# Where the tiles of a two-layer graph network stand in on-chip memory: small tiles moved, two pads dropped, the second layer's row tiles grouped by row

## The chip, the cores and the metric

One core of a Trainium2 chip runs the whole program. The metric is device time in microseconds (us) from launch to end, the median over several executions. Below, PE is the matrix engine (TensorE; PEld is its loading of weights), DVE is VectorE, ACT is ScalarE, POOL is GpSimd and SP is SyncE, which here only issues transfers.

## The reference

Two graph layers run one after the other on 10,000 nodes with 512 features and 2,500 edges of three types. Each normalizes, rectifies, applies the layer and adds the result to its input.

```python
h = jnp.maximum(_layernorm(x, axis=-1), 0.0)
x = x + _L0_gnn_ref(h, edge_index, edge_type_3, ...)
h = jnp.maximum(_layernorm(x, axis=-1), 0.0)
x = x + _L1_gnn_ref(h, edge_index, ...)
...
out = x @ W_self + b_self                      # layer 0
for r in range(3):
    agg = segment_sum(x[src] * (edge_type == r), dst)
    out = out + relu((x + agg) @ W1[r] + b1[r]) @ W2[r] + b2[r]
...
# layer 1: edges and self loops weighted by rsqrt(degree), then two products
agg = segment_sum((embedding @ W_gcn)[src] * norm, dst) + b_gcn
return agg @ W_dense + b_dense
```

## The kernel before

The nodes are worked on in 20 blocks of 512 (the last has 272). Every float32 product is made of three passes over operands split into a high and a low part, so `split_product` (lines 282 to 284) issues three matmuls per 128 x 128 weights and 512 columns.

Edges are sorted beforehand into 60 groups, one for each block and edge type, of up to 64 edges. For a group, an indirect transfer issued by POOL gathers the source rows into a tile `x` of 128 partitions. DVE writes `select`, a 128 x 512 matrix of ones and zeros that says which row goes to which node of the block. ACT normalizes and rectifies `x` into `y`, and copies `y` into `xr`, whose partitions from 64 on DVE replaces by the low part of the same rows. PE then multiplies: `xr` (128 columns at a time) is the loaded operand and `select` the streamed one, four matmuls for a group (line 1160 in layer 0, line 1294 in layer 1), and the sums land in PSUM.

Layer 0 has one set of these tiles, `rows0` (`x`, `xr`, `select`, `small`; `y` is `x` itself). Layer 1 has six sets in turn, `rows1_0` to `rows1_5`, three for blocks of even number and three for odd ones, and a seventh for groups of over 64 edges, which these edges don't have.

All of this is hand-placed. `sb(name, shape, type, list)` allocates the next stretch of each partition's memory on a stack, rounded up to 32 bytes; a `with ExitStack()` that closes gives its stretch back, so that what follows lies over it. Tiles of layer 1 (`layer1`) lie over tiles of layer 0 (`layer0`), and first-stage tiles lie over those used later. Order of the work is not set by this: each engine's instruction list is written by hand in the blocks for SP, POOL, ACT, DVE and PE, and semaphores named in the code connect them.

The places follow from the sizes, and for the program before they are these. Each tile that PE reads at full width (`ws`, `w1`, `w2`, `h`, the `g`, `u` and `hid` tiles, `rows0`'s `xr` and `select`, and layer 1's seven `xr` and seven `select`) starts at a byte address that is a multiple of 64. Two unused tiles, `line_rest0` (64 bytes) and `line_rest2` (160 bytes), stand between others. Layer 1's `x` tiles are 2064 bytes wide and so take 2080; those of sets 0, 2, 4 start at a multiple of 64, those of sets 1, 3, 5 start 32 bytes past one, and all `y` tiles start 32 bytes past one. `h` begins at 139392, `rows0.x` at 213120 and `res0` at 219328.

Of the kernel before, what the change touches and what calls it, by code (L numbers as in the profile page):

```python
# [6 lines left out]
def build_program(nc, x, src, dst, edge_type, w_self, b_self, w1, b1, w2, b2, w_gcn, b_gcn, w_dense, b_dense, out):  # L7
# [13 lines left out]
    F32, F32R, BF16, I32 = mybir.dt.float32, mybir.dt.float32r, mybir.dt.bfloat16, mybir.dt.int32  # L21
    ALU, ACT, AX = mybir.AluOpType, mybir.ActivationFunctionType, mybir.AxisListType

    N, D = x.shape
    E = src.shape[0]
    R = w1.shape[0]
    P, J = 128, 4
    BN = P * J
    NB = -(-N // BN)
    LAST = N - (NB - 1) * BN  # L30
    TAIL = [min(P, LAST - j) for j in range(0, LAST, P)]
    KC = D // 128
    W = NB * R
    EP = 125
    EJ = E // EP
    SLOTS = 64
    MAXR = -(-E // SLOTS)
    XW = D + 4
# [33 lines left out]
    with ExitStack() as ctx:  # L72
        def sb(name, shape, dt=F32, into=ctx):
            return into.enter_context(nc.sbuf_tensor(name, shape, dt))
# [4 lines left out]
        def low_in_place(name, shape, into=ctx):  # L79

            with ExitStack() as at:
                whole = sb(name + "_whole", shape, F32, at)
            return whole, sb(name + "_lo", shape, F32R, into)
# [9 lines left out]
        slots = sb("slots_sb", [128, 2, W], I32)  # L93
        slot_src, slot_col = slots[:, 0, :], slots[:, 1, :].bitcast(F32)
        rounds_sb = sb("rounds_sb", [128, 1], I32)
        top, bg_col = sb("top", [128, 2], F32), sb("bg_col", [128, KC], F32)
        index, entry0 = sb("index0", [128, 1], I32), sb("more0_entry", [128, 2], I32)


        prt, qidx = (sb(n, [EP, EJ], F32) for n in ("prt", "qidx"))  # L100
        sb("line_rest0", [128, 16], F32)

        RES, TURN, TILES = 4, 4, 2 * R
        layer1 = ExitStack()
        with layer1:
            res1 = [sb(f"res1_{i}", [P, J, XW], F32, layer1) for i in (2, 3, 1, 0)]
            res1 = [res1[3], res1[2], res1[0], res1[1]]
            def tiles_of(n, k, dt):
                return [sb(f"rows1_{i}_{n}", [128, k], dt, layer1) for i in range(TILES + 1)]

            xr1, select1 = tiles_of("xr", D, F32R), tiles_of("select", BN, F32R)
            tiles1 = list(zip(tiles_of("x", XW, F32), tiles_of("y", D, F32), xr1, select1))
            index1 = [sb(f"index1_{i}", [128, 1], I32, layer1) for i in range(TILES)]
            entry1 = sb("more1_entry", [128, 2], I32, layer1)

        layer0 = ExitStack()
# [17 lines left out]
            ones, b1_rows = sb("ones", [R + 1, 128], F32, at), sb("b1_rows", [STEPS, 128], F32, at)  # L134
        w2_hi = sb("w2_hi", [128, R * KC, D], F32R, layer0)
        (w1_whole, w1_lo), (w2_whole, w2_lo) = (low_in_place(n, [128, R * KC, D], layer0) for n in ("w1", "w2"))
        rank = sb("rank", [EP, EJ], F32, layer0)
        sb("line_rest2", [128, 40], F32, layer0)
        h = sb("h0", [P, J, D], F32, layer0)
        x_in, tail_in = sem("x_in"), sem("tail_in")  # L140

# [211 lines left out]
            return engine.value_load(rounds_sb[0:1, 0:1], min_val=0, max_val=MAXR - 1)  # L353


        weights = [(w_self, ws_whole[:, :, :], ws_hi[:, :, :], ws_lo[:, :, :])]
        for r in range(R):
            at = slice(r * KC, (r + 1) * KC)
# [29 lines left out]
            act.activation(hi, whole, ACT.Copy).then_inc(w_high, 1)  # L388

        with layer0:  # L390
            def half(n):
                return sb(n, [128, KC, BN], F32R, layer0)

# [2 lines left out]
            with ExitStack() as at:  # L396
                ranks = sb("ranks", [EP, W, EJ], F32, at)
            g0, g1 = ((half(f"g_hi{i}"), half(f"g_lo{i}")) for i in range(2))
            g_hi, g_lo = zip(g0, g1, g0)
            ht = sb("ht0", [128, KC, BN], F32, layer0)  # L400
# [4 lines left out]
            with ExitStack() as at:  # L405
                dense_hi, (dense_whole, dense_lo) = (
                    sb("dense_hi", [128, KC, D], F32R, at), low_in_place("dense", [128, KC, D], at))
            u1 = half("u_hi1"), half("u_lo1")
            hid_hi = [sb(f"hid_hi{i}", [128, BN], F32R, layer0) for i in range(2)]
            hid_lo = [sb(f"hid_lo{i}", [128, BN], F32R, layer0) for i in range(2)]  # L410
            with ExitStack() as at:
                sb("before_xr", [128, D + 8], F32, at)
                srcf, dstf, typef, blk, col, bucket = (
                    sb(n, [EP, EJ], F32, at) for n in ("srcf", "dstf", "typef", "blk", "col", "bucket"))
                ints, iota_w = sb("ints", [EP, 3, EJ], I32, at), sb("iota_w", [EP, W], F32, at)
                bg_rows = sb("bg_rows", [KC, 128], F32, at)
            rows = Rows("rows0", layer0, True)
            with ExitStack() as at:
                gcn_t = sb("gcn_t", [128, KC, D], F32, at)
            res = sb("res0", [P, J, XW], F32, layer0)  # L420
            nodes, outs = Nodes("nodes0", layer0, 0), Nodes("outs0", layer0, 1)
            with ExitStack() as at:
                iota_p, iota_q = (sb(n, [EP, k], F32, at) for n, k in (("iota_p", P), ("iota_q", NB * J)))
            root, y2, deg = (sb(n, [P, NB * J], F32, layer0) for n in ("root", "y2", "deg"))
            more = Rounds("more0", layer0, x, Rows("more_rows0", layer0, True, rows), entry0)
            out_bank = [layer0.enter_context(nc.psum_tensor(f"out_bank{j}", [128, 512], F32)) for j in range(J)]
            hid_bank = [layer0.enter_context(nc.psum_tensor(f"hid_bank{i}", [128, 512], F32)) for i in range(2)]
            sum_bank = [layer0.enter_context(nc.psum_tensor(f"sum_bank{i}", [128, 512], F32)) for i in range(2)]
# [41 lines left out]
            with nc.Block() as block:  # L470
# [201 lines left out]
                def _(act):  # L672
# [6 lines left out]
                    def transposed_first(half):  # L679
                        for c in (2 * half, 2 * half + 1):  # L680
                            act.wait_ge(t_done, half + 1)
                            act.activation(ht[:, c, :], u_bank[c][:, 0:BN], ACT.Copy).then_inc(t_copied, 1)
                        for c in (2 * half, 2 * half + 1):
                            act.wait_ge(t_copied, 2 * half + 2)
                            act.activation(g_hi[1][:, c, :], ht[:, c, :], ACT.Copy).then_inc(self_high, 1)
# [736 lines left out]
```

## Time and profile before

| | before |
|---|---|
| median of 3 runs | 1945.86 us (1945.7 to 1947.45) |
| the profiled execution: time | 1945.86 us |
| the profiled execution: span from first to last instruction | 1944.4 us |
| PE busy | 1908.4 us, 8592 matmuls |
| DVE busy | 1412.5 us |
| ACT busy | 834.9 us |
| POOL busy | 356.6 us |
| bytes moved by transfers | 137.36 MB |

The span and the time of the same execution differ by 1.5 us, which lies outside the instructions. Busy shares are averages: layer 0 runs until about 1620 us, and layer 1 fills the rest. A matmul's recorded duration runs to its modelled end and overlaps the next one, so the pace of PE is read from start to start.

### The profile page before, as it was taken

The page shows a single profiled execution, that of the slowest core. Times are in us where ns is not written, and L with a number is a line of the kernel's source. Part 1 is how long each engine was busy: PE and PEld are TensorE (multiplying, and loading weights), DVE is VectorE, ACT ScalarE, POOL GpSimd, SP SyncE. Part 2 cuts the span into 40 slices and gives each one's busy share as a digit, 9 for nine tenths or more (in the row PEclk, how much of TensorE's full clock was granted, in tenths as well). Part 3 has the DMA queues.
Part 4 walks back from the last instruction along what each step waited for, and adds up shares of the span by engine and source line. Part 5 has one row for each costly group of instructions (what it writes and reads, how often), then busy time and mean ns, then how long its engine had stood idle before and what let it go on. Part 6 is the DMA issues. An engine that isn't in the chain of part 4 may idle for free.

```text
span 1944.4 us, 26704 instructions
## 1 busy us (share of the span) xinstructions
PE 1908.4 (98%) x8592; PEld 1576.0 (81%) x8592; DVE 1412.5 (73%) x2771; ACT 834.9 (43%) x1408; POOL 356.6 (18%) x385
## 2 busy tenths in 40 slices
PE   7899999999999999999999999999999998999999
PEld 5678888888888888888888888888888886888887
DVE  7786677776767767667777676686766766788886
ACT  4434343343443434434334344343443445555553
POOL 1101101011010110110101101011011013755552
PEclk9999999999999999999999999999999999999999
DMA  5302202012022020120201202102011023455553
GB/s 181 117 8 70 73 7 73 34 41 72 7 74 69 12 74 9 66 71 8 73 34 42 74 7 73 70 9 74 15 62 63 5 81 127 148 181 172 166 166 117
DMA packets 67830, 137.36 MB, mean 71 GB/s; under 512 B 7227, under 2 KB 7243, under 8 KB 67424
## 3 DMA queue, kind: packets, MB, share of 16 engines
q1 hardware_dynamic: 58038, 115.34, 16.7%
q0 software_dynamic: 9600, 20.59, 3.8%
q14 instruction: 128, 1.05, 0.2%
q8 instruction: 22, 0.36, 0.1%
q10 hardware_dynamic: 42, 0.02, 0.0%
HBM read 104.76 MB, written 42.17 MB: 76 GB/s over the span
## 4 chain that ended last, share of the span: by engine, by line
PE 93%; DVE 4%; ACT 1%; issue 1%; DMA 0%; POOL 0%; SPq 0%; DVEq 0%; POOLq 0%; ACTq 0%
PE out_bank L282 18%; PE out_bank L284 18%; PE out_bank L283 18%; PE hid_bank L282 11%; PE hid_bank L283 10%; PE hid_bank L284 10%; PE sum_bank L1160 3%; PE sum_bank L1294 1%; PE hid_bank L1294 1%; PE sum_bank L1287 1%; PE hid_bank L1287 1%; DVE w_lo L383 1%; DVE ht L869 1%; PE out_bank L1323 1%; DVE hid_lo L901 0%
## 5 line engine op out<-in xcount | busy, mean ns | idle before, releaser
L282 PE MATMUL out_bank<-w_hi,hid_hi 128*128 128x512 f32 x936 | 365.8, 391 | 7.2 <-DVE hid_lo L901 5.0
L282 PE MATMUL hid_bank<-g_hi,w_hi 128*128 128x512 f32 (+1 forms) x960 | 369.9, 385 | 1.9 <-issue 0.6
L901 DVE TENSOR_TENSOR hid_lo<-hid_bank,hid_hi 128x512 fp32r<-128x512 f32 x236 | 162.9, 690 | 287.0 <-ACT hid_hi L708 231.5
L283 PE MATMUL hid_bank<-g_lo,w_hi 128*128 128x512 f32 (+1 forms) x960 | 369.5, 385 | 0.0
L284 PE MATMUL hid_bank<-g_hi,w_lo 128*128 128x512 f32 (+1 forms) x960 | 369.4, 385 | 0.0
L283 PE MATMUL out_bank<-w_lo,hid_hi 128*128 128x512 f32 x936 | 364.4, 389 | 0.0
L284 PE MATMUL out_bank<-w_hi,hid_lo 128*128 128x512 f32 x936 | 364.4, 389 | 0.0
L704 ACT ACTIVATE hid_bank<-hid_bank,b_col 128x512 f32<-128x512 f32 x240 | 157.3, 655 | 236.1 <-PE hid_bank L284 236.1
L592 POOL COPY index<-slots_sb 128x1 int32 (+1 forms) x60 | 11.3, 188 | 1300.0 <-DVE rows_xr L191 1271.4
L698 ACT ACTIVATE g_hi<-sum_bank 128x512 fp32r<-128x512 f32 x240 | 141.3, 600 | 239.8 <-DVE sum_bank L888 239.8
L869 DVE STREAM_TRANSPOSE ht<-h 32x512 f32<-32x512 f32 x304 | 213.5, 702 | 4.5
L282 PEld LDWEIGHTS out_bank<-w_hi,hid_hi 128*128 128x128 f32 x936 | 175.7, 188 | 48.5 <-DVE hid_lo L901 7.9
L282 PEld LDWEIGHTS hid_bank<-g_hi,w_hi 128*128 128x128 f32 x960 | 180.8, 188 | 39.3 <-issue 1.5
L283 PEld LDWEIGHTS hid_bank<-g_lo,w_hi 128*128 128x128 f32 x960 | 180.8, 188 | 36.0
L284 PEld LDWEIGHTS hid_bank<-g_hi,w_lo 128*128 128x128 f32 x960 | 180.8, 188 | 35.8
L284 PEld LDWEIGHTS out_bank<-w_hi,hid_lo 128*128 128x128 f32 x936 | 175.7, 188 | 36.9
L283 PEld LDWEIGHTS out_bank<-w_lo,hid_hi 128*128 128x128 f32 x936 | 175.8, 188 | 35.4
L282 PE MATMUL out_bank<-ws_hi,g_hi 128*128 128x512 f32 x476 | 187.1, 393 | 3.3 <-DVE g_lo L1010 2.6
L283 PE MATMUL out_bank<-ws_lo,g_hi 128*128 128x512 f32 x476 | 186.8, 392 | 0.0
L284 PE MATMUL out_bank<-ws_hi,g_lo 128*128 128x512 f32 x476 | 186.7, 392 | 0.0
L888 DVE TENSOR_TENSOR sum_bank<-sum_bank,ht 128x512 f32<-128x512 f32 x240 | 155.3, 693 | 26.7 <-PE sum_bank L1160 26.7
L893 DVE TENSOR_TENSOR g_lo<-sum_bank,g_hi 128x512 fp32r<-128x512 f32 x240 | 154.6, 686 | 7.1
(203 smaller groups left out, 2630.6 us busy)
## 6 DMA issues: line engine op xcount, KB each, us to landing
mid<-res SPq DMA_DIRECT2D x19, 1032.0 KB, 4.6
res<-mid SPq DMA_DIRECT2D x19, 1032.0 KB, 6.0
h<-in_x SPq DMA_DIRECT2D x19, 1024.0 KB, 7.3
res<-in_x SPq DMA_DIRECT2D x19, 1024.0 KB, 5.2
out<-res SPq DMA_DIRECT2D x19, 1024.0 KB, 4.7
w_whole<-in_L_gnn_W SPq DMA_DIRECT2D x6, 1024.0 KB, 14.1
dense_first<-in_L_gnn_W_dense SPq DMA_DIRECT2D x1, 1024.0 KB, 7.7
ws_whole<-in_L_gnn_W_self SPq DMA_DIRECT2D x1, 1024.0 KB, 9.8
```

Of the source, the lines that this page charges most:

```text
L282: pe.matmul(bank, s_hi, m_hi, start=start, stop=False)
L283: pe.matmul(bank, s_hi, m_lo, start=False, stop=False)
L284: return pe.matmul(bank, s_lo, m_hi, start=False, stop=stop)
L698: act.activation(g_hi[r][:, c, :], sum_bank[c % 2][:, 0:BN], ACT.Copy).then_inc(g_high, 1)
L704: act.activation(z, z, ACT.Relu, bias=b1_col[:, s:s + 1]).then_inc(z_relued, 1)
L869: step = dve.transpose(ht[32 * q:32 * q + 32, :, :].rearrange("p c (j a i) -> p j c a i", j=J, i=32)[:, :, :, a, :], h[32 * a:32 * a + 32, ...
L888: dve.tensor_tensor(bank, bank, ht[:, c, :], ALU.add).then_inc(agg_added, 1)
L893: dve.tensor_tensor(g_lo[r][:, c, :], sum_bank[c % 2][:, 0:BN], g_hi[r][:, c, :].bitcast(F32), ALU.subtract).then_inc(g_ready, 1)
L901: dve.tensor_tensor(lo, hid_bank[s % 2][:, 0:BN], hi.bitcast(F32), ALU.subtract)\
L1160: mm = pe.matmul(sum_bank[c % 2][:, 0:BN], rows.xr[:, c * 128:(c + 1) * 128], rows.select[:, :], start=True, stop=True)
L1287: mm = pe.matmul(u_bank[c][:, j * P:(j + 1) * P], h[:, j, c * 128:(c + 1) * 128], ident[:, :], start=(j == 0), stop=False, is_transpose=True)
L1294: mm = pe.matmul(u_bank[c][:, 0:cols], tile.xr[:, c * 128:(c + 1) * 128], tile.select[:, 0:cols], start=False, stop=(r == R - 1))
```

## The change

No instruction, wait or transfer is added or removed; tiles get other places.

- `top`, `bg_col`, `index0`, `prt`, `qidx` and the two pads leave the stretch ahead of the layers, which ends at 40448 and no longer at 40832. The weights of layer 0 and `res1` of layer 1 move down by 384 bytes.
- `nodes0`, `prt`, `qidx`, `rank`, `root`, `y2`, `deg`, `top` and `bg_col` now follow `h`, then come `gcn_t` and `res0` (which used to be near the end), then the `g`, `ht`, `u` and `hid` tiles.
- `index0` (4 bytes, rounded to 32) stands right ahead of `rows0`. `rows0.x`, `.xr` and `.select` begin at 222368, 224416 and 226464, each 32 bytes past a multiple of 64.
- Layer 1's tiles were seven `xr`, seven `select`, seven `x`, seven `y`. They are now grouped by set, `x`, `y`, `xr`, `select` for each, 8224 bytes a set from 73664 on. The `y`, `xr` and `select` of sets 0, 2, 4 start 32 bytes past a multiple of 64, those of sets 1, 3, 5 at a multiple. The `x` tiles keep what they had.
- `more0_entry` is allocated by the helper and not passed in.

Every other tile that PE reads at full width still starts at a multiple of 64.

```diff
-        top, bg_col = sb("top", [128, 2], F32), sb("bg_col", [128, KC], F32)
-        index, entry0 = sb("index0", [128, 1], I32), sb("more0_entry", [128, 2], I32)
-
-
-        prt, qidx = (sb(n, [EP, EJ], F32) for n in ("prt", "qidx"))
-        sb("line_rest0", [128, 16], F32)
...
-            def tiles_of(n, k, dt):
-                return [sb(f"rows1_{i}_{n}", [128, k], dt, layer1) for i in range(TILES + 1)]
-
-            xr1, select1 = tiles_of("xr", D, F32R), tiles_of("select", BN, F32R)
-            tiles1 = list(zip(tiles_of("x", XW, F32), tiles_of("y", D, F32), xr1, select1))
             index1 = [sb(f"index1_{i}", [128, 1], I32, layer1) for i in range(TILES)]
+            tiles1 = [[sb(f"rows1_{i}_{n}", [128, k], dt, layer1)
+                       for n, k, dt in (("x", XW, F32), ("y", D, F32), ("xr", D, F32R), ("select", BN, F32R))]
+                      for i in range(TILES + 1)]
...
-        rank = sb("rank", [EP, EJ], F32, layer0)
-        sb("line_rest2", [128, 40], F32, layer0)
         h = sb("h0", [P, J, D], F32, layer0)
...
+        nodes = Nodes("nodes0", layer0, 0)
+        prt, qidx, rank = (sb(n, [EP, EJ], F32, layer0) for n in ("prt", "qidx", "rank"))
+        with ExitStack() as at:
+            iota_p, iota_q = (sb(n, [EP, k], F32, at) for n, k in (("iota_p", P), ("iota_q", NB * J)))
+        root, y2, deg = (sb(n, [P, NB * J], F32, layer0) for n in ("root", "y2", "deg"))
+        top = sb("top", [128, 2], F32, layer0)
+        bg_col = sb("bg_col", [128, KC], F32, layer0)
...
+            with ExitStack() as at:
+                gcn_t = sb("gcn_t", [128, KC, D], F32, at)
+            res = sb("res0", [P, J, XW], F32, layer0)
...
+            index = sb("index0", [128, 1], I32, layer0)
...
             rows = Rows("rows0", layer0, True)
-            with ExitStack() as at:
-                gcn_t = sb("gcn_t", [128, KC, D], F32, at)
-            res = sb("res0", [P, J, XW], F32, layer0)
-            nodes, outs = Nodes("nodes0", layer0, 0), Nodes("outs0", layer0, 1)
-            with ExitStack() as at:
-                iota_p, iota_q = (sb(n, [EP, k], F32, at) for n, k in (("iota_p", P), ("iota_q", NB * J)))
-            root, y2, deg = (sb(n, [P, NB * J], F32, layer0) for n in ("root", "y2", "deg"))
-            more = Rounds("more0", layer0, x, Rows("more_rows0", layer0, True, rows), entry0)
+            outs = Nodes("outs0", layer0, 1)
+            more = Rounds("more0", layer0, x, Rows("more_rows0", layer0, True, rows))
```

## Rows read from the trace of the kernel before

**Rows 1.** The page: busy us, share of span, instructions of each engine.

```profile
PE 1908.4 (98%) x8592; PEld 1576.0 (81%) x8592; DVE 1412.5 (73%) x2771; ACT 834.9 (43%) x1408; POOL 356.6 (18%) x385
```

**Rows 2.** The page: the chain that ended last, by engine.

```profile
PE 93%; DVE 4%; ACT 1%; issue 1%; DMA 0%; POOL 0%; SPq 0%; DVEq 0%; POOLq 0%; ACTq 0%
```

**Rows 3.** Busy time by stretch: PE, PEld, DVE, ACT, POOL, granted clock, transfers.

```profile
140.00:1500.00 1360.00, 1360.00 (x5997) 1124.26 (x5997) 970.89 (x2124) 541.93 (x945) 145.31 (x139) 1.00 0.14 48
1640.00:1940.00 300.00, 298.99 (x1471) 252.13 (x1472) 238.34 (x270) 167.95 (x265) 170.09 (x187) 0.99 0.48 157
```

**Rows 4.** Timeline of PE in layer 0: start us, us, instruction (twelve from 706.92 on).

```profile
706.92 0.39 PE L282 MATMUL out_bank<-w_hi,hid_hi 128*128 128x512 f32 x1
...
709.42 0.39 PE L284 MATMUL out_bank<-w_hi,hid_lo 128*128 128x512 f32 x1
709.64 0.62 PE L1160 MATMUL sum_bank<-rows_select,rows_xr 128*128 128x512 f32 x2
710.10 0.39 PE L282 MATMUL hid_bank<-g_hi,w_hi 128*128 128x512 f32 x1
```

**Rows 5.** Lines 1160 and 1294 alone: duration min/median/max ns, count, shapes.

```profile
L1160 PEld LDWEIGHTS sum_bank<-rows_select,rows_xr x240: 187/188/338, 44.2 to 1591.1; 128*128 128x128 f32 x120
L1160 PE MATMUL sum_bank<-rows_select,rows_xr x240: 389/389/794, 44.2 to 1591.3; 128*128 128x512 f32 x120
L1294 PE MATMUL sum_bank<-rows_select,rows_xr x120: 285/389/502, 1634.4 to 1924.6; 128*128 128x512 f32 x114, 128*128 128x272 f32 x6
L1294 PE MATMUL hid_bank<-rows_select,rows_xr x120: 284/389/397, 1635.0 to 1924.9; 128*128 128x512 f32 x114, 128*128 128x272 f32 x6
```

**Rows 6.** Timeline of PE: forty matmuls that stream every twentieth float of `pairs`.

```profile
22.89 10.37 PE L1323 MATMUL out_bank<-pairs,pick 125*128 125x120 f32 x40 [0.99 <-DVE pick L1049]
```

**Rows 7.** Groups by shape: busy us, mean ns of one, idle before them.

```profile
L207 ACT ACTIVATE rows_y<-rows_x 128x512 f32<-128x512 f32 x60 | 48.4, 806 | 0.6 <-DMA rows_x<-mid,index 0.6
L207 ACT ACTIVATE rows_x<-rows_x,rows_small 128x512 f32<-128x512 f32 x60 | 48.4, 806 | 1.1 <-DVE rows_small L186 1.1
L209 ACT ACTIVATE rows_xr<-rows_y 128x512 fp32r<-128x512 f32 x60 | 38.1, 635 | 1.9
L209 ACT ACTIVATE rows_xr<-rows_x 128x512 fp32r<-128x512 f32 x60 | 37.9, 632 | 1.9
L191 DVE TENSOR_TENSOR rows_xr<-rows_y,rows_xr 64x512 fp32r<-64x512 f32 x60 | 92.3, 1538 | 40.0 <-ACT rows_xr L209 39.3
L191 DVE TENSOR_TENSOR rows_xr<-rows_x,rows_xr 64x512 fp32r<-64x512 f32 x60 | 41.4, 690 | 29.1 <-ACT rows_xr L209 28.5
```

**Rows 8.** Waits: who waited for whom, us in total, times, longest.

```profile
POOL index L592 <- DVE rows_xr L191: 1271.4, 59, 32.0
PE sum_bank L1160 <- DVE rows_xr L191: 3.7, 1, 3.7
PE sum_bank L1294 <- DVE rows_xr L191: 1.7, 3, 1.4
PEld sum_bank L1294 <- DVE rows_xr L191: 2.8, 3, 1.6
```

**Rows 9.** The chain that ended last, in order of time: the first gather.

```profile
35.63 3.46 DMA rows_x<-in_x,index
```

**Rows 10.** Timeline of DVE and POOL in layer 1, the same moments.

```profile
1701.85 4.66 DVE L191 TENSOR_TENSOR rows_xr<-rows_y,rows_xr 64x512 fp32r<-64x512 f32 x1 [1.44 <-ACT rows_xr L209]
...
1707.04 0.69 DVE L191 TENSOR_TENSOR rows_xr<-rows_y,rows_xr 64x512 fp32r<-64x512 f32 x1
...
1700.91 5.04 POOL L645 TENSOR_TENSOR res<-res,bias_sb 128x512 f32<-128x512 f32 x4
```

## The prediction

> **What bounds the kernel now.** I read the page's busy times first, then the chain that ended last, then the stretches, and only then single matmuls. PE is busy for 98% of the span [rows 1], and 93% of the chain that set the end is PE [rows 2]. Between 140 and 1500 us, PE is busy for all 1360 us, at a granted clock of 1.00, the 2.4 GHz level; in layer 1, from 1640 us on, it is busy for 298.99 of 300 us [rows 3]. So nothing that runs beside PE can save much, and whatever makes one of PE's own matmuls longer is paid in full. That narrows the question to what the moved places do to PE's reading, and to the few moments at which PE waits.
>
> The pace of PE is uniform. From 706.92 to 709.64 us twelve matmuls start, 2.72 us / 12 = 0.2267 us each, and two of line 1160, which stream `select`, take 0.46 us together, 0.23 each [rows 4]. 512 columns at 2.4 GHz are 0.2133 us; the remaining 13.3 ns are more than the columns need. All streamed and loaded operands there start at a multiple of 64 bytes.
>
> **The change part by part.** Instructions, waits and transfers stay the same in number and order, so each term is a number of instructions times what another start address does to one of them.
>
> Which matmuls get a shifted operand: all 240 of line 1160, since `rows0.xr` and `rows0.select` both move to 32 bytes past a multiple of 64. Of the 240 of line 1294 [rows 5], those on sets 0, 2 and 4: even blocks use sets 0 to 2 (two shifted), odd blocks 3 to 5 (one shifted), so 10 x 2 x 4 + 10 x 1 x 4 = 120. Together 360, 4% of PE's 8592 [rows 1].
>
> What a shift does to the streamed operand, `select`: no float32 matmul of before streams from a place off 64 bytes, so the price is bounded. Below, it is zero: 512 floats are as many bytes wherever they start, and nothing in the rows excludes it. Nor do I see how it could be less than zero, since aligned reads already pace all others. Above, I use the forty matmuls of line 1323, which stream 120 floats that lie 80 bytes apart, so that each is in another place: 10.37 us / 40 is 0.259 us, and with the last one's drain left out about 0.255, hence 2.1 ns per float [rows 6] against 0.44 in a full stream. If a shift made every one of the 32 pieces of 64 bytes in a row of `select` straddle two, and each further piece cost such a jump less one column (2.1 - 0.4 = 1.7 ns), a matmul would take 32 x 1.7 = 54 ns more. Between these ends, the nearest row is the contiguous stream itself: its 13.3 ns over the columns, spread over 32 pieces, are 0.42 ns, one clock, per piece. If a piece that straddles pays this twice, a shifted matmul takes 13.3 ns more. I take this value: 360 x 13.3 ns = 4.8 us. The ends are 0 and 360 x 54 ns = 19.4 us.
>
> The loaded operand, `xr`, shifts with it. A load takes 188 ns [rows 5] and lies under a matmul of 227 ns; it has only 8 pieces of 64 bytes for 128 floats, so at the price above it grows by 3 ns and at the dear end by 14, and still lies under 227. Cost: nothing, and the cover is the matmul before it. If loads grew by over 39 ns, the rest would be paid 360 times.
>
> ACT and DVE on the shifted tiles: layer 1 of before already has all six `y` at 32 bytes past a multiple of 64, and half of its `x`. ACT's copy of `y` takes 635 ns there and 632 in layer 0, where it starts at a multiple; its reading of `x` 806 and 806 [rows 7]. So they get 0 to 3 ns, hidden under PE. DVE's subtraction from `y` takes 690 ns in layer 0 [rows 7] and 0.69 us in layer 1 when nothing is in its way [rows 10]. Zero here too. The writes of `select` and `xr` to shifted places have no such row; a whole repeat, 0.5 to 0.7 us, would lie in a loop that has 1271.4 us of slack in all (POOL's wait before a gather, 59 times, some 21 us each [rows 8]).
>
> The gathers into `rows0.x`, now shifted: 59 of 60 are covered by that same slack, since `rows.ready` releases POOL long before the next set is wanted. The first is on the chain, 3.46 us [rows 9]. Between nothing and a full repeat, 3.5 us, could be added; nearest are the ACT and DVE reads above, which don't change with the place, so I take 0 and keep 3.5 for the range.
>
> Moving `nodes0`, `deg`, `prt`, `res0`, the `g`, `hid` and weight tiles: all that PE reads of them keep multiples of 64, the rest is read by ACT, DVE, POOL and transfers, for which rows 7 show no price. I take 0, and the cover is again PE's full queue.
>
> Sum: the profiled execution took 1945.86 us, the same as the median of the runs, so 1945.9 + 4.8 + 0 = 1950.7 us.
>
> **The rivals.** First, *a shift costs PE nothing* (not slower). For it: the addresses are still multiples of 32 bytes, the pieces that PE really fetches may be smaller than 64, and no pace in the trace depends on where a tile lies. Against it: the unexplained 13.3 ns look like one clock per 64 bytes, and the jumps of line 1323 show that PE does pay for leaving a piece. The time is 1945.9, or 1949.4 with the first gather at its dear end. The Trainium skill, "SBUF — State Buffer", section "Specifications (TRN2)", speaks for this rival: it gives 16-byte cachelines, with a penalty for each cross to a new line. By it a shift of 32 bytes leaves every line whole and the sum would be 1945.9; that jumps cost something agrees with line 1323, and whether whole lines are all that counts no row here shows.
>
> Second, *the dear end*: every straddled piece costs a jump, 1945.9 + 19.4 = 1965.3. For it stands line 1323; against it, that its floats share nothing with their neighbours, while a straddled piece still gives eight floats on each side to hide under. A full repeat of each shifted stream, 227 ns more, would be 360 x 0.227 = 82 us and 2028; I see no row for it and keep it as a tail.
>
> Third, *layer 1 gets faster* (the other side). There DVE's subtraction takes 1538 ns on average against 690 [rows 7]. If the 43 kB between `y` and `xr` caused this, tiles side by side would end it, and PE's waits for `rows_xr` at line 1294, 1.7 and 2.8 us [rows 8], would go: 1945.9 - 4.5 = 1941.4. This decides only if the excess is one of place. Against it: the subtraction that took 4.66 us ran while POOL's bias additions ran, and one of the same block took 0.69 after they had ended [rows 10].
>
> **How the numbers follow.** The measurement of this kernel can tell about 0.2%, 3.9 us, from no change. Chances: a clock per straddled piece, +4.8 us, 0.38 (of this 0.08 falls within 0.2%, if only one of the operands' streams pays, or only in part); no price 0.33; the dear end 0.16; a full repeat 0.06; faster 0.07. So slower is 0.30 + 0.16 + 0.06 = 0.52, same 0.08 + 0.33 = 0.41, faster 0.07. The likeliest gives 1950.7. The range goes from 1944.0 (no price, and half a wait of the third rival gone) to 1966.0 (the dear end); outside are the full repeat and most of the faster case, about 0.12. The likeliest case alone spans 1948 to 1954.
>
> **What would show it.** In the changed kernel's timeline, the two matmuls of line 1160 should be 0.24 us apart and not 0.227, those of line 1294 0.24 on sets 0, 2, 4 and 0.227 on sets 1, 3, 5, block by block, and all other lines unchanged. If 1160 keeps 0.227, the first rival holds. If they are 0.28, the second. Loads of line 1160 over 227 ns would show that I was wrong about the loaded operand; a longer wait of PE for `rows_xr`, that the gathers or DVE aren't hidden. A different pace at lines 282 to 284, whose operands keep their alignment, would show that something other than the start within 64 bytes matters, such as which tiles are neighbours; I have no term for that, and it would make the prediction wrong.

## The result and the profile after

| | before | after |
|---|---|---|
| median of 4 runs | 1945.78 us (1945.27 to 1947.45) | 1975.73 us (1974.57 to 1976.55) |
| after / before, 95% interval | | 1.0152 [1.0138, 1.0168] |
| the profiled execution: time, span | 1945.86, 1944.4 us | 1975.86, 1974.3 us |

The change makes the kernel 30 us slower. The prediction had the direction, but 1975.7 lies well outside its range of 1944 to 1966.

Busy time by engine on the page of the kernel after, beside [rows 1]:

```profile
PE 1939.1 (98%) x8592; PEld 1580.1 (80%) x8592; DVE 1413.2 (72%) x2771; ACT 835.8 (42%) x1408; POOL 357.0 (18%) x385
```

PE's busy time grew by 30.7 us, and the time of the profiled execution by 30.0. DVE, ACT and POOL each grew by less than 1 us, and the number of instructions is the same on each engine. So PE doesn't wait longer; the same matmuls take longer.

Busy time by stretch of the kernel after (us, then busy us and instructions of PE, PEld, DVE, ACT, POOL, and the granted clock), beside the first of [rows 3]:

```profile
140.00:1500.00 1360.00, 1360.00 (x5878) 1105.15 (x5877) 957.12 (x2085) 535.24 (x931) 143.88 (x136) 1.00 0.13 46
```

This row would mislead whoever reads only the busy share. PE is busy for 1360 of 1360 us in both kernels, at a granted clock of 1.00 in both. But it starts 5878 matmuls here and 5997 before: 1360 / 5878 is 231.4 ns each, and 1360 / 5997 is 226.8.

The timeline of PE in layer 0 of the kernel after (start us, us, instruction) says which ones. Lines 282 to 284 are now 273 to 275, 1160 is 1158 and 1294 is 1292.

```profile
714.62 0.40 PE L273 MATMUL hid_bank<-g_hi,w_hi 128*128 128x512 f32 x1
...
720.21 0.40 PE L273 MATMUL out_bank<-w_hi,hid_hi 128*128 128x512 f32 x1
...
722.78 0.39 PE L275 MATMUL out_bank<-w_hi,hid_lo 128*128 128x512 f32 x1
723.01 0.62 PE L1158 MATMUL sum_bank<-rows_select,rows_xr 128*128 128x512 f32 x2
723.47 0.39 PE L273 MATMUL hid_bank<-g_hi,w_hi 128*128 128x512 f32 x1
```

Behind the arrow the streamed operand stands first, and the loaded one second. Twenty-four matmuls that load the weights `w` start between 714.62 and 720.21 us: 5.59 / 24 = 0.2329 us each. Twelve that stream `w` start between 720.21 and 723.01: 2.80 / 12 = 0.2333. Before, the twelve that stream `w` in [rows 4] were at 0.2267, and so were the twenty-four that load it ahead of them, from this line to 706.92 us (5.44 / 24):

```profile
701.48 0.39 PE L282 MATMUL hid_bank<-g_hi,w_hi 128*128 128x512 f32 x1
```

The two of line 1158, whose operands are the ones that moved off a multiple of 64, take 0.46 us together here, as they did in [rows 4].

The products with the weights `ws`, whose place is the same in both kernels, keep their pace. In layer 1 of the kernel after, 23 of them take 5.21 us, 0.2265 each (timeline of PE):

```profile
1740.71 0.39 PE L273 MATMUL out_bank<-ws_hi,g_hi 128*128 128x512 f32 x1
...
1745.92 0.39 PE L275 MATMUL out_bank<-ws_hi,g_lo 128*128 128x512 f32 x1
```

Groups by shape of the kernel before (busy us, mean ns of one, idle before):

```profile
L282 PE MATMUL out_bank<-w_hi,hid_hi 128*128 128x512 f32 x936 | 365.8, 391 | 7.2 <-DVE hid_lo L901 5.0 <-DVE w_lo L383 2.2
L282 PE MATMUL hid_bank<-g_hi,w_hi 128*128 128x512 f32 x912 | 355.9, 390 | 0.7 <-issue 0.6
L282 PE MATMUL out_bank<-ws_hi,g_hi 128*128 128x512 f32 x476 | 187.1, 393 | 3.3 <-DVE g_lo L1010 2.6 <-DVE g_lo L877 0.6
```

The same groups of the kernel after; the lower three answer to [rows 7], where these lines are 209 and 191:

```profile
L273 PE MATMUL out_bank<-w_hi,hid_hi 128*128 128x512 f32 x936 | 370.9, 396 | 4.6 <-DVE hid_lo L899 2.6 <-DVE w_lo L382 2.0
L273 PE MATMUL hid_bank<-g_hi,w_hi 128*128 128x512 f32 x912 | 361.3, 396 | 2.5 <-issue 2.4
L273 PE MATMUL out_bank<-ws_hi,g_hi 128*128 128x512 f32 x476 | 187.4, 394 | 3.3 <-DVE g_lo L1008 2.7 <-DVE g_lo L875 0.6
...
L200 ACT ACTIVATE rows_xr<-rows_x 128x512 fp32r<-128x512 f32 x60 | 37.9, 632 | 1.9
L182 DVE TENSOR_TENSOR rows_xr<-rows_y,rows_xr 64x512 fp32r<-64x512 f32 x60 | 85.1, 1418 | 39.6 <-ACT rows_xr L200 39.1
L182 DVE TENSOR_TENSOR rows_xr<-rows_x,rows_xr 64x512 fp32r<-64x512 f32 x60 | 41.4, 689 | 29.1 <-ACT rows_xr L200 28.5
```

The products with `w` and those with `ws` are the same instruction in shape and type. From one start to the next over the two whole traces, the 5688 matmuls of layer 0 with `w` (2880 that load it, 2808 that stream it) take 29.6 us more than before, 5.2 ns each; from the first start to the last, PE's row is 30.6 us longer. That is nearly all of the loss, and it lies in matmuls for which the prediction had a term of 0.

The shifted lines alone (duration min/median/max), and two waits, beside [rows 5] and [rows 8]:

```profile
L1158 PEld LDWEIGHTS sum_bank<-rows_select,rows_xr x240: 187/188/333, 43.7 to 1621.9; 128*128 128x128 f32 x120
L1158 PE MATMUL sum_bank<-rows_select,rows_xr x240: 388/392/795, 43.7 to 1622.2; 128*128 128x512 f32 x120
L1292 PE MATMUL sum_bank<-rows_select,rows_xr x120: 284/395/504, 1663.4 to 1954.6; 128*128 128x512 f32 x114, 128*128 128x272 f32 x6
...
POOL index L590 <- DVE rows_xr L182: 1300.3, 59, 33.0
PE sum_bank L1292 <- DVE rows_xr L182: 1.0, 3, 0.7
```

The loads still take 188 ns, the gathers have 1300 us of slack, and PE waits no longer for the rows.

The prediction had named a sign for line 1292: 0.24 us on sets 0, 2, 4, whose tiles start off a multiple of 64, and 0.227 on sets 1, 3, 5, block by block. That sign didn't come. From start to start, on average over the blocks, the first three matmuls of a block's second set take 236, 228 to 229 and 232 ns both in even blocks (set 1, at a multiple of 64) and in odd ones (set 4, off it). The first three of the third set take 227 to 228 in both (set 2, off it, and set 5, at it). Before, all of these took 227 to 228.

### The profile page after: what moved, and what is told of

It reads as the page before. It is cut to its first block, busy times and chain, and to the rows that moved or that the text cites. A ratio compares the mean times of both kernels' runs of the same rounds, so it can differ in the third digit from the quotient of the medians.

```text
span 1974.3 us, 26704 instructions
## 1 busy us (share of the span) xinstructions
PE 1939.1 (98%) x8592; PEld 1580.1 (80%) x8592; DVE 1413.2 (72%) x2771; ACT 835.8 (42%) x1408; POOL 357.0 (18%) x385
## 4 chain that ended last, share of the span: by engine, by line
PE 94%; DVE 4%; ACT 1%; issue 0%; DMA 0%; SPq 0%; POOL 0%; DVEq 0%; POOLq 0%; ACTq 0%
PE out_bank L273 18%; PE out_bank L275 18%; PE out_bank L274 18%; PE hid_bank L273 11%; PE hid_bank L275 11%; PE hid_bank L274 11%; PE sum_bank L1158 3%; PE sum_bank L1292 1%; PE hid_bank L1292 1%; PE hid_bank L1285 1%; PE sum_bank L1285 1%; DVE w_lo L382 1%; PE out_bank L1321 1%; DVE ht L867 0%; DVE hid_lo L899 0%
## 5 line engine op out<-in xcount | busy, mean ns | idle before, releaser
L273 PE MATMUL hid_bank<-g_hi,w_hi 128*128 128x512 f32 (+1 forms) x960 | 375.3, 391 | 3.6 <-issue 2.4
L273 PE MATMUL out_bank<-w_hi,hid_hi 128*128 128x512 f32 x936 | 370.9, 396 | 4.6 <-DVE hid_lo L899 2.6
L275 PE MATMUL hid_bank<-g_hi,w_lo 128*128 128x512 f32 (+1 forms) x960 | 374.0, 390 | 0.0
L275 PE MATMUL out_bank<-w_hi,hid_lo 128*128 128x512 f32 x936 | 369.3, 394 | 0.0
L274 PE MATMUL out_bank<-w_lo,hid_hi 128*128 128x512 f32 x936 | 368.6, 394 | 0.0
## 6 DMA issues: line engine op xcount, KB each, us to landing
w_whole<-in_L_gnn_W SPq DMA_DIRECT2D x6, 1024.0 KB, 13.7
```

The source lines that it names most:

```text
L273: pe.matmul(bank, s_hi, m_hi, start=start, stop=False)
L274: pe.matmul(bank, s_hi, m_lo, start=False, stop=False)
L275: return pe.matmul(bank, s_lo, m_hi, start=False, stop=stop)
```

## The experiments

What do the products with `w` have that those with `ws` lack? Here is where tiles start, modulo 256 bytes, as it follows from the sizes:

| tiles | before | after |
|---|---|---|
| `w1`, `w2` | 128 | 0 |
| `ws`, `g`, `hid`, `u` | 128 | 128 |
| `rows0`: `xr`, `select` | 128 | 160 |
| layer 1's `xr` and `select` of a set | 128 | 224 for set 0, 32 more for each next set |

This gave the theory: what counts is whether the tile that PE streams and the one it loads meanwhile for the next matmul start at the same byte modulo 256. Its rivals were that a start off a multiple of 64 costs, as the prediction had it; that the new neighbours or the order of the tiles cost, through other engines; and that the absolute place of the weights does.

**PE by itself.** No other engine works; one tile is loaded from and one streamed, both starting at multiples of 2048, 48 matmuls for each pair of offsets, with one narrow matmul between sets. Nothing of the graph network is computed; `x` is copied to the output.

```python
pe.matmul(bank[i % 2][:, :], loaded[:, s:s + 128], streamed[:, m:m + 512], start=True, stop=True)
```

> PE alone, nothing beside it: rows of 48 float32 matmuls of 512 columns, the loaded tile and the streamed tile each starting at a chosen number of bytes past a multiple of 2048. It computes none of the graph network and copies x to the output. Theory of the relative place (PE's load of the next weights and its running stream hinder each other when their starts differ within 256 bytes): 227 ns a matmul when the two starts are equal modulo 256, about 232 when they differ by 128, something between or beyond at other differences, and 227 again when both are shifted alike. Theory of the start address (what counts is a start off a multiple of 64): 227 at 64, 128, 192, 256, 384, 512, more at 16 and 32 for either tile, and more when both are shifted by 16 or 32. Theory of the neighbours (it needs other engines or transfers near by): 227 in all rows.

The timeline of PE, by pairs of lines; a set's pace is the start of the narrow matmul behind it, less its own start, over 48:

```profile
22.35 11.07 PE L44 MATMUL bank<-streamed,loaded 128*128 128x512 f32 x48
33.25 0.28 PE L49 MATMUL gap<-streamed,loaded 128*128 128x256 f32 x1
33.37 11.36 PE L44 MATMUL bank<-streamed,loaded 128*128 128x512 f32 x48
44.56 0.28 PE L49 MATMUL gap<-streamed,loaded 128*128 128x256 f32 x1
...
78.67 11.32 PE L44 MATMUL bank<-streamed,loaded 128*128 128x512 f32 x48
89.82 0.28 PE L49 MATMUL gap<-streamed,loaded 128*128 128x256 f32 x1
...
123.69 11.08 PE L44 MATMUL bank<-streamed,loaded 128*128 128x512 f32 x48
134.61 0.28 PE L49 MATMUL gap<-streamed,loaded 128*128 128x256 f32 x1
...
235.36 11.37 PE L44 MATMUL bank<-streamed,loaded 128*128 128x512 f32 x48
246.56 0.28 PE L49 MATMUL gap<-streamed,loaded 128*128 128x256 f32 x1
...
291.50 11.11 PE L44 MATMUL bank<-streamed,loaded 128*128 128x512 f32 x48
302.46 0.28 PE L49 MATMUL gap<-streamed,loaded 128*128 128x256 f32 x1
```

The six sets are: equal starts, 10.90 / 48 = 227.1 ns; the loaded tile 16 bytes further, 233.1; 128 bytes, 232.3; 256 bytes, 227.5; the streamed tile 64 bytes further, 233.3; both tiles 32 bytes further, 228.3. All offsets of the loaded tile, in ns per matmul:

| the loaded tile further by (bytes) | 0 | 16 | 32 | 64 | 96 | 128 | 160 | 192 | 224 | 256 | 288 | 320 | 384 | 448 | 512 | 768 | 1024 |
|---|---|---|---|---|---|---|---|---|---|---|---|---|---|---|---|---|---|
| ns | 227.1 | 233.1 | 233.1 | 233.3 | 234.2 | 232.3 | 233.1 | 229.0 | 233.3 | 227.5 | 233.8 | 233.3 | 232.3 | 229.2 | 227.1 | 227.3 | 227.3 |

With the streamed tile moved instead: 16 bytes 231.7, 32, 64 and 128 bytes 233.3, 256 bytes 227.1, 384 bytes 232.5. With both moved alike: 16 bytes 231.0, 32 bytes 228.3 (226.9 once steady), 64 bytes 227.5, 128 bytes 227.3. So starts that are equal modulo 256 bytes give the short pace wherever the two tiles stand, except at 16 bytes, where even equal starts pay 4 ns, and all unequal starts cost more. By how much isn't settled by the difference alone: 64 bytes behind, the loaded tile gives 229.0 ns when it is the one moved (192 in the table), and 233.3 when the streamed tile is moved 64 up; 128 bytes apart gives 232.3 or 233.3. The granted clock was 1.00 from the first of these sets to the last, and no other engine was at work, so neighbours and other engines aren't needed for the effect.

**The weights alone moved, in the kernel before.** Everything else keeps its place.

```diff
-        sb("line_rest0", [128, 16], F32)
+        sb("line_rest0", [128, 48], F32)
...
-        sb("line_rest2", [128, 40], F32, layer0)
+        sb("line_rest2", [128, 8], F32, layer0)
```

> The kernel before with one thing changed: the weights of layer 0 (and layer 1's tiles under them) stand 128 bytes higher, at a multiple of 256, the rest stays where it was, 128 bytes past one. All rows tiles keep multiples of 64. Theory of the relative place: the products of layer 0 with w1 and w2 go from 227 to 232 ns, 5600 of them, so about +30 us, near 1976; products with W_self and layer 1 keep 227. Theory of the start address: 1946, no change, as no start leaves a multiple of 64. Theory of the neighbours: 1946, as no tile gets another neighbour.

1979.69 us (1978.92 to 1980.58) against 1944.89; ratio 1.0177 [1.016, 1.0194], or 34.4 us slower. 128 bytes on the weights, in a kernel that is otherwise as before, cost even more than the whole change. Its stretch:

```profile
140.00:1500.00 1360.00, 1360.00 (x5859) 1101.03 (x5858) 954.43 (x2080) 532.63 (x927) 143.80 (x136) 1.00 0.13 46
```

5859 matmuls in the stretch are 232.1 ns each. Over the whole trace, waits left out, products that load `w` are at 233.1 and those that stream it at 232.8; in the change they were at 232.0 and 232.1. PE alone shows two rhythms at a difference of 128 bytes too: 232.3 with the loaded tile moved and 233.3 with the streamed one, and 233.1 with the loaded one in a later run. Why a kernel falls into one or the other stays open.

**The row tiles of layer 0 alone moved by 32 bytes, in the kernel before.** This is the step that the prediction priced.

```diff
+            sb("shift_rows", [128, 8], F32, layer0)
...
             rows = Rows("rows0", layer0, True)
+            sb("shift_back", [128, 8], F32, layer0)
```

> The kernel before with one thing changed: layer 0's x, xr and select stand 32 bytes higher, off a multiple of 64 as in the changed kernel. This is the term of the prediction by itself, 240 of its 360 matmuls. Theory of the start address, at the prediction's price: +3.2 us, 1949, with 240 ns at line 1160; if the start address made the whole loss, +20 to +30 us. Theory of the relative place: within 1 us of 1946, since xr and select keep their distance to each other and only the pairs at the seams change.

1947.62 us (1945.97 to 1948.27) against 1944.89; ratio 1.0013 [1.0003, 1.0022], some 2.5 us. By the time alone this is nearer to the price of the start address, 3.2 us, than to the "within 1 us" of the relative place, and the interval holds both. The trace tells where it falls. Timeline of PE around the aggregation (line 1160 is 1162 here):

```profile
710.35 0.40 PE L284 MATMUL out_bank<-w_hi,hid_lo 128*128 128x512 f32 x1
710.59 0.62 PE L1162 MATMUL sum_bank<-rows_select,rows_xr 128*128 128x512 f32 x2
711.04 0.39 PE L282 MATMUL hid_bank<-g_hi,w_hi 128*128 128x512 f32 x1
711.27 0.40 PE L283 MATMUL hid_bank<-g_lo,w_hi 128*128 128x512 f32 x1
711.51 0.39 PE L284 MATMUL hid_bank<-g_hi,w_lo 128*128 128x512 f32 x1
```

The two matmuls that stream the shifted `select` take 0.45 us together, and the matmul ahead of them takes 0.24: under it the shifted `xr` is loaded while unshifted weights stream.

Up to 1500 us some 108 such places have no wait. On average over them, from start to start, all these matmuls took 226.7 ns before. With the shift, the one ahead takes 235.0, the first that streams `select` 230.0 and the second 226.7, the three behind them 231.7, 232.6 and 230.8, and the next 226.7 again. That is 26.6 ns a place, 3.2 us for 120 places. The price is thus around the seams between products, and an eighth of it on the two shifted matmuls. But the theory names only the matmul ahead and the second shifted one, during which unshifted weights are loaded. The latter pays nothing, while three behind it pay though both their tiles start alike. In the run of PE by itself the matmuls behind a narrow one do the same: at equal starts the first five of a set take 233, 236, 228, 232 and 231 ns before the pace is 227. So it looks as if PE needs a few matmuls to settle after a disturbance; what in PE does this isn't shown.

**The change, with `w`, `g`, `hid`, `u` and `ws` at equal starts again.** The row tiles stay shifted, and the new order stays.

```diff
+        sb("pad_w", [128, 32], F32)
         RES, TURN, TILES = 4, 4, 2 * R
...
         with layer0:
+            sb("pad_g", [128, 32], F32, layer0)
```

> The changed kernel with two pads of 128 bytes, so that w1 and w2 stand again 128 bytes past a multiple of 256 like W_self, the g, hid and u tiles. All of the change's order stays, and the rows tiles stay 32 bytes off 64 in layer 0 and in sets 0, 2, 4 of layer 1. Theory of the relative place: the loss is gone, 1946 to 1950 (what is left is the price of the shifted rows). Theory of the start address: 1976, since the shifted rows are still there. Theory of the neighbours: 1976, since the order of the tiles is that of the changed kernel.

1947.94 us (1946.93 to 1949.27) against 1944.89; ratio 1.0016 [1.0006, 1.0025], some 3.1 us. Two pads of 128 bytes give back 27 of the 30 us. What is left is the shifted row tiles of both layers; it can't be told from the 2.5 us of layer 0 alone in the run above, as the two intervals overlap.

**The change, with `g`, `hid` and `u` moved and the weights not.** Now `w` agrees with its partners, and `ws` doesn't.

```diff
         with layer0:
+            sb("pad_g", [128, 32], F32, layer0)
```

> The changed kernel with one pad of 128 bytes ahead of gcn_t, so that the g, hid and u tiles go up to a multiple of 256, where w1 and w2 are, while W_self stays 128 past one. Theory of the relative place: the loss moves. Products with w1 and w2 go back to 227 ns; products with W_self, 1428 in layer 0 and 468 in layer 1, load g or u 128 bytes off what they stream and go to about 233, as the pair 0 and 128 did alone: 1896 x 6.5 = +12.3 us, and with some 2.5 us for the shifted rows 1960. Theory of the weights' own place (a multiple of 256 is bad by itself): 1976 or more, as the weights are still there.

1958.79 us (1953.71 to 1959.89) against 1944.78; ratio 1.0073 [1.0056, 1.009], or 14 us. The timeline of PE: 12 matmuls that load `w` in 2.72 us, 0.2267 each, and 35 that stream `ws` in layer 1 in 8.13 us, 0.2323 each.

```profile
703.79 0.39 PE L273 MATMUL hid_bank<-g_hi,w_hi 128*128 128x512 f32 x1
...
706.51 0.39 PE L273 MATMUL out_bank<-w_hi,hid_hi 128*128 128x512 f32 x1
...
1730.38 0.39 PE L273 MATMUL out_bank<-ws_hi,u_hi 128*128 128x512 f32 x1
...
1738.51 0.39 PE L275 MATMUL out_bank<-ws_hi,u_lo 128*128 128x512 f32 x1
```

The slow pace left the products with `w`, though these weights stand where the change put them, and went to those with `ws`, though `ws` stands where it always did. The absolute place of a tile is therefore not the cause.

**The weights 256 bytes up, in the kernel before.** `rank` moves behind `deg`, so that the rest keeps its place.

```diff
-        sb("line_rest0", [128, 16], F32)
+        sb("line_rest0", [128, 80], F32)
...
-        rank = sb("rank", [EP, EJ], F32, layer0)
-        sb("line_rest2", [128, 40], F32, layer0)
...
+            rank = sb("rank", [EP, EJ], F32, layer0)
             more = Rounds("more0", layer0, x, Rows("more_rows0", layer0, True, rows), entry0)
```

> The kernel before with the weights of layer 0 and layer 1's tiles 256 bytes higher (rank, 80 bytes, goes to the end to make room), everything else in place. Theory of the relative place with a period of 256: 1945, no change, 227 ns at all products. If the distance itself counted and not its rest modulo 256, or if any move from the place of before did: up to 1979, as with 128.

1944.65 us (1941.89 to 1945.84) against 1944.78; ratio 0.9998 [0.9988, 1.0007]. From 140 to 1500 us it starts 5998 matmuls, one from the 5997 of before. Twice the shift that cost 34 us costs nothing: the period of 256 bytes holds in the kernel too.

**The weights 64 bytes down, in the kernel before.** Every start is still a multiple of 64.

```diff
-        sb("line_rest0", [128, 16], F32)
...
-        sb("line_rest2", [128, 40], F32, layer0)
+        sb("line_rest2", [128, 56], F32, layer0)
```

> The kernel before with the weights of layer 0 and layer 1's tiles 64 bytes lower, everything else in place; all starts are still multiples of 64. By the paces of PE alone: products that load w and stream g (loaded 64 below, as 192 and 0 alone) 229 ns, those that load hid and stream w (loaded 64 above) 233.3, so 2880 x 2.3 + 2808 x 6.6 = +25 us, about 1970, and the two kinds of products differ. Theory of the start off a multiple of 64: no change, 1945. A theory in which only a difference of 128 hurts: 1945.

1972.83 us (1968.75 to 1973.51) against 1944.78; ratio 1.0138 [1.0121, 1.0155], or 27 us. The timeline of PE: 12 matmuls that stream `w` in 2.80 us, and behind the aggregation 12 that load it in 2.75 us.

```profile
717.78 0.39 PE L281 MATMUL out_bank<-w_hi,hid_hi 128*128 128x512 f32 x1
...
720.58 0.62 PE L1159 MATMUL sum_bank<-rows_select,rows_xr 128*128 128x512 f32 x2
721.04 0.39 PE L281 MATMUL hid_bank<-g_hi,w_hi 128*128 128x512 f32 x1
...
723.79 0.39 PE L281 MATMUL out_bank<-w_hi,hid_hi 128*128 128x512 f32 x1
```

PE alone forecast that the two kinds differ. With the loaded tile 64 bytes behind the streamed one (192 in the table) it gave 229.0 ns, and 64 ahead 233.3; here they are 229.2 and 233.3. But 229 isn't the whole story. In the whole trace there are 207 unbroken rows of matmuls that load `w`. Without the first three and the last of each, 153 of these rows run at 229 to 230 ns, and 54 at 233, which is what PE alone gave with the streamed tile moved 64 up. The rows that stream `w` are all at 233 to 234. So one and the same pair of starts has two rhythms within one kernel, and the loss is 27 us and not the 25 that the milder one would give.

**What the 13.3 ns over the columns are.** PE alone again, with fewer streamed columns `n` or fewer loaded columns `l`, at equal starts and at starts 128 bytes apart. Nothing of the graph network is computed.

```python
pe.matmul(bank[i % 2][0:l, 0:n], loaded[:, s:s + l], streamed[:, 0:n], start=True, stop=True)
```

> PE alone again: rows of 48 matmuls with 128, 64 or 32 loaded columns and 512 streamed, then 128 loaded and 448, 384, 320, 256 streamed, first with both tiles starting alike, then with the loaded one 128 bytes further. It computes none of the graph network and copies x to the output. The prediction's reading of the 13.3 ns over the columns (one clock for each 64 bytes streamed): 226.7 at 512 whatever is loaded, and 198.3, 170, 141.7, 113.3 ns for the shorter streams. If the 13.3 ns belong to the load that runs beside the stream: about 220 with 64 loaded columns and 217 with 32, and 200, 173, 147, 120 for the shorter streams. With the loaded tile 128 bytes further, the relative place's extra of some 6 ns should shrink with fewer loaded columns if it is the load that disturbs the stream.

Timeline of PE: at equal starts the sets of 512 columns, of 64 loaded columns, and of 256 streamed columns, and behind them the set of 512 with starts 128 bytes apart:

```profile
22.54 11.07 PE L42 MATMUL bank<-streamed,loaded 128*128 128x512 f32 x48
33.45 0.25 PE L45 MATMUL gap<-streamed,loaded 128*128 128x192 f32 x1
33.53 11.20 PE L42 MATMUL bank<-streamed,loaded 128*64 128x512 f32 x48
44.57 0.25 PE L45 MATMUL gap<-streamed,loaded 128*128 128x192 f32 x1
...
81.29 5.95 PE L42 MATMUL bank<-streamed,loaded 128*128 128x256 f32 x48
87.07 0.25 PE L45 MATMUL gap<-streamed,loaded 128*128 128x192 f32 x1
87.16 11.35 PE L42 MATMUL bank<-streamed,loaded 128*128 128x512 f32 x48
98.35 0.25 PE L45 MATMUL gap<-streamed,loaded 128*128 128x192 f32 x1
```

512 streamed columns take 227.3 ns each, 384 take 173.8, 320 take 147.1 and 256 take 120.4. Less the columns at 2.4 GHz (213.3, 160.0, 133.3 and 106.7) that leaves 14.0, 13.8, 13.8 and 13.7 ns; only 448 columns leave more, 16.5. So the excess is a fixed price of a matmul and doesn't grow with the bytes streamed. It doesn't shrink with the load either: 64 loaded columns take 230.0 ns and 32 take 231.7, and not the 220 and 217 that would follow if the load made the 13.3 ns. With starts 128 bytes apart, 512 columns take 233.1, 384 take 176.5, 320 take 147.1 and 256 take 119.2: the extra price of unequal starts is 5.8 ns at 512 columns, 2.7 at 384, and gone at 320 and 256. It is gone with fewer loaded columns too: 229.6 ns at 64 and 230.6 at 32. That is what was expected if it is the load that disturbs the stream, but the form with fewer loaded columns is slower at equal starts, so it doesn't prove it.

**The change, with every tile that PE reads at full width at the same start.** All that it reorders and groups stays.

```diff
+        sb("pad_w", [128, 32], F32)
         RES, TURN, TILES = 4, 4, 2 * R
...
+            sb("pad_rows1", [128, 8], F32, layer1)
             tiles1 = [[sb(f"rows1_{i}_{n}", [128, k], dt, layer1)
-                       for n, k, dt in (("x", XW, F32), ("y", D, F32), ("xr", D, F32R), ("select", BN, F32R))]
+                       for n, k, dt in (("x", XW, F32), ("y", D, F32), ("xr", D, F32R), ("select", BN, F32R), ("pad", 56, F32))]
                       for i in range(TILES + 1)]
+            tiles1 = [t[0:4] for t in tiles1]
...
         with layer0:
+            index = sb("index0", [128, 1], I32, layer0)
+            sb("pad_g", [128, 24], F32, layer0)
...
-            index = sb("index0", [128, 1], I32, layer0)
```

> The changed kernel, its order and its grouping by set kept, with pads only, so that every tile that PE loads or streams at full width starts 128 bytes past a multiple of 256, the rows tiles of both layers too. Theory of the relative place: nothing of the loss is left, 1944 to 1946. If the grouping of layer 1's tiles by set, or res0 and the small tiles in their new places, cost something by themselves: that much more, visible from about 2 us on.

1945.16 us (1939.67 to 1945.7) against 1945.16; ratio 0.9996 [0.9987, 1.0005]. The order, the grouping by set and the neighbours cost nothing that shows within 0.1%; with the last 3 us, of the shifted row tiles, the whole loss is gone. Its stretch has 5998 matmuls again:

```profile
140.00:1500.00 1360.00, 1360.00 (x5998) 1124.42 (x5997) 971.48 (x2124) 541.66 (x945) 144.81 (x138) 1.00 0.14 48
```

**The identity at the same start, in the kernel before.** It was the one full-width operand at another start, 192 modulo 256.

```diff
-        b1_col = sb("b1_col", [128, STEPS])
         ident = sb("ident", [128, 128])
+        b1_col = sb("b1_col", [128, STEPS])
```

> The kernel before with b1_col and ident exchanged, so that ident, the streamed operand of the 348 transposes (109 ns each now, 192 bytes past a multiple of 256 while what they load lies 128 past one), starts 128 past one too. Theory of the relative place, if these short matmuls feel it as the long ones do: up to 2.5 ns each, 0.9 us less, below what a comparison can tell; the pace in the trace decides. If the load sets their pace: 109 ns and no change.

1945.49 us (1944.11 to 1947.53) against 1945.16; ratio 1.0001 [0.9992, 1.001]. The transposes stay at 109 ns. The effect that is there at 512 columns doesn't show at their 128, and none of these versions beats the kernel before.

## Why the prediction was right or wrong

- **What bounds the kernel: right.** PE sets the end, and what makes its matmuls longer is paid in full: PE's busy time grew by 30.7 us and the time by 30.
- **"All that PE reads of them keep multiples of 64 ... I take 0": this step failed.** It covered the `g`, `hid` and weight tiles, and asked of each tile by itself whether its start is good. What counts is a pair, the streamed tile and the one loaded meanwhile. The weights moved by 384 bytes, which is 128 modulo 256, and the `g` and `hid` tiles ended where they had been modulo 256. The term of 0 was 29.6 us in the trace, and giving the pairs equal starts took 27 us off the time. The weights alone, moved by 128 bytes in the kernel before, cost 34.4. The prediction had named a different pace at these lines as what would make it wrong, and that is what came, though not for the reason it gave as an example, the neighbours.
- **The shifted row tiles, "a clock per straddled piece", +4.8 us: wrong in mechanism, and near in size by luck.** The shift cost 2.5 us for layer 0 and 3.1 for both layers. But with layer 0's rows alone moved, the two shifted matmuls of a pair together pay 3.3 ns where twice 13.3 was forecast; the other 23.3 ns fall on the matmul ahead of them and on the three behind. And the 13.3 ns that were read as one clock per 64 bytes are a fixed price per matmul, 13.7 ns at 256 columns and 14.0 at 512.
- **The loaded operand, "still lies under 227": right as to its duration, misleading as an argument.** Loads of line 1158 still take 188 ns and end under the matmul before. Yet the load's place, against that of the stream, changes the pace by 5 ns in the kernel after, so a load that is hidden in time isn't hidden in effect. The Trainium skill, "SBUF — State Buffer", section "Who interferes with whom", says that PE reads its moving operand and its weights through two independent ports, and that PE never waits on anyone. No other engine made PE slower in these runs, which agrees; but with PE alone at work, the same matmul took 227 or 233 ns by where its two operands start. So the place of what is loaded and the place of what is streamed don't act independently on the pace, and here the measurement decides.
- **ACT, DVE and the gathers at 0: right.** On the shifted tiles of layer 0, ACT takes 632 ns and DVE 689, as in [rows 7], POOL's slack before a gather is 1300 us, and the change with all starts equal is at 0.9996 of before.
- **The rivals.** That a shift costs nothing doesn't hold for the row tiles either: the interval of layer 0's alone, 1.0003 to 1.0022, lies above 1. Beside it the prediction set the Trainium skill's "SBUF — State Buffer", section "Specifications (TRN2)", with its 16-byte lines. Starts that differ by 32 bytes leave all lines whole, and yet cost 6 ns a matmul in PE's run alone; whole lines are not all that counts. The price of a jump, which stood for the dear end and against this rival, was also read too high. Line 1323 streams plain float32, of which each matmul of the code is recorded as two (twenty as forty), and its 2.1 ns per float were set against a stream of the other type (fp32r), which the split operands have. Line 1344 of the kernel before is plain float32 too, with 512 floats side by side. Its two start at 17.73 us and the next matmul at 18.79, which is 1.0 ns per float at a granted clock of 1.00; so about half of the 2.1 isn't the jump. The dear end and a full repeat did not happen: the medians of lines 1158 and 1292 are 392 and 395 ns against 389 in [rows 5]. Layer 1 did not get faster: DVE's subtraction went from 1538 to 1418 ns and PE's wait for it at line 1292 from 1.7 to 1.0 us, which is too little to see.
- **The chances.** Slower had the largest, 0.52, but for reasons that account for a tenth of the loss, so that the direction came out right is mostly luck. All cases of a slower kernel were about the 360 matmuls that moved off 64; none was about the 5688 that kept it.

## What to carry to other kernels

Where PE is the bound and works through products like these, of 512 columns with a load for each, allocate the tiles that it streams and the tiles that it loads at the same start modulo 256 bytes, and check this again whenever a small tile ahead of them grows, moves or goes; 128 bytes on the weights alone made 1.8% here. Ask of a moved operand not only how it is aligned by itself, but how it stands to its partner in the same instruction stream. A busy share can't show such a loss: count the matmuls in a stretch of fixed length, or read the pace from start to start.

## What the runs showed of the hardware

- With 512 columns of fp32r, the type that the split operands have, and PE alone at work, equal starts modulo 256 bytes give 227 ns a matmul and all others 229 to 234 ns. A loaded tile 64 bytes behind the streamed one runs at 229.0 or at 233.3, and in one kernel at both; the loaded tile 96 bytes ahead was the dearest (234.2).
- At equal starts a multiple of 32 bytes is enough (226.6 to 226.9 once steady); 16 bytes off, it is 231.0.
- A disturbance can be paid over several matmuls: five at 228 to 236 ns behind a narrow one of 256 columns, three at 231 to 233 behind the shifted row tiles. Behind a narrow one of 192 columns, only the first was longer (254).
- Each such matmul costs 13.7 to 14.0 ns beyond its columns at 2.4 GHz, for 256 to 512 columns (16.5 at 448), and fewer loaded columns make it longer, not shorter: 230.0 ns at 64 and 231.7 at 32.
- What in PE makes unequal starts slow, why one pair of starts has two rhythms, and why the effect is gone at 320 streamed columns and below and at 64 loaded ones, wasn't settled by these runs. Nor was it tested apart whether the partner that counts is the tile loaded meanwhile for the next matmul or the one loaded for the matmul itself, as both start alike within a product. The matmul ahead of the shifted row tiles (235.0 ns) speaks for the former, the second shifted one (226.7) against it.
